# Local-attention stacks: where the gelus, the first gating product and one softmax stand in the order of the work

### Which function is being tuned?

```python
for i in range(DEPTH):                       # 6 layers, 16 heads of 64, windows of 32
    x = attn_layer(shift_tokens(x), Wqkv[i], q_scale[i], k_scale[i], Wo[i]) + x
    x = ffn_layer(shift_tokens(x), ln_g[i], ln_b[i], W1[i], b1[i], W2[i], b2[i]) + x
# attn_layer: q, k l2-normalised, rotated; softmax over own window of 32 keys and the one before
#   attn = softmax(where(mask, -big, q @ k2.T * 8)); out = attn @ v2; return out @ Wo
# ffn_layer:
xn = (x - mu) / sqrt(var + 1e-5) * g + bln
a, gate = split(xn @ W1 + b1, 2)             # 341 columns each
return a * gelu(gate, approximate=False) @ W2 + b2
```

### Which lines change?

It moves operations within the in-order programs of four engines and adds none. Scalar engine: at k = 0 the first gelu stands ahead of the values' copy and the second right behind it; at k = 1 the third gelu stands ahead of the copy of qT; the exponentials of the tile whose scores are made at k = 0 are taken one step later, after the table is loaded back at k = 1. VectorE: the sum and the inverse of that tile follow in step k = 1, between the add of the output and the second rotation. GpSimd: at k = 1 the first `add_parts` stands ahead of the product with the inverse. TensorE: the first gating product stands ahead of the scores at k = 0; at k = 1 the transposes of the probabilities stand behind the two `up` products.

```diff
--- before.py
+++ after.py
@@ -421,6 +421,8 @@
 
             def step(t):
                 s, k, i, o, p, m = t.s, t.k, t.i, t.o, t.p, t.m
+                if t.front and k == 1:
+                    add_parts(i, 0)
                 if t.out:
                     wait(pool, inv_ready, o + 1)
                     pool.tensor_tensor(probs[:, p, :, :], probs[:, p, :, :],
@@ -430,8 +432,9 @@
                     wait(pool, xg_ready, m + 1)
                     pool.tensor_tensor(xn[:, :], xn[:, :], ln_gb[:, m // B, 1:2].to_broadcast([P, S]),
                                        ALU.add).then_inc(xn_ready, 1)
+                if t.front and k != 1:
+                    add_parts(i, 0)
                 if t.front:
-                    add_parts(i, 0)
                     norm_qk(i, 0)
                     add_parts(i, 1)
                     norm_qk(i, 1)
@@ -508,6 +511,10 @@
                     rotate(s, k, 0)
                 if t.add:
                     add_output(w, t.ws, (k + 1) % TPB)
+                if t.out and k == 1:
+
+                    sum_probs(o, p)
+                    inverse(o)
                 if t.front:
                     turn_pairs(s, k, 1)
                 if t.mlp and k == 2:
@@ -524,7 +531,7 @@
                     wait(dve, g_full, 3 * m)
                     dve.scalar_tensor_tensor(out=xn[:, :], in0=ps_m[0][:, :], scalar=ln_gb[:, m // B, 0:1],
                                              in1=rstd[:, :], op0=ALU.mult, op1=ALU.mult).then_inc(xg_ready, 1)
-                if t.attend:
+                if t.attend and k != 0:
                     sum_probs(a, 1 - p)
                 if t.mlp and k == 2:
                     wait(dve, down_full, m + 1)
@@ -575,6 +582,10 @@
                 act.activation(hidden[0:n, c, :], ps_m[c % 2][0:n, :], ACT.Gelu,
                                bias=b_1[0:n, m // B, 3 + c:4 + c]).then_inc(gelu_ready, 1)
 
+            def exp(a, pa):
+                wait(act, diff_ready, a + 1)
+                act.activation(probs[:, pa, :, :], probs[:, pa, :, :], ACT.Exp).then_inc(exp_ready, 1)
+
             def step(t):
                 s, k, i, a, o, w, p, m = t.s, t.k, t.i, t.a, t.o, t.w, t.p, t.m
                 if t.add:
@@ -585,13 +596,16 @@
                 if t.front:
                     square(i, 0)
                     square(i, 1)
+                if t.mlp and k == 1:
+                    gelu(m, 2)
                 if t.attend:
                     wait(act, qT_full, a + 1)
                     wait(act, s_full, a)
                     act.activation(qT[:, :, :].rearrange("p c t -> p (c t)"), ps_t[:, :], ACT.Copy).then_inc(qT_ready, 1)
                 if t.mlp and k == 1:
-                    gelu(m, 2)
                     act.preload_act_table_set("natural_log_exp_and_others")
+                if t.out and k == 1:
+                    exp(o, p)
                 if t.attend:
                     wait(act, kT_full, a + 1)
                     wait(act, s_full, a)
@@ -619,6 +633,8 @@
                                    ACT.Copy).then_inc(pT_ready, 1)
                 if t.front:
                     rnorm(i, 1)
+                if t.mlp and k == 0:
+                    gelu(m, 0)
                 if t.front:
                     wait(act, v_full, 2 * i + 2)
                     if k > 0:
@@ -627,12 +643,10 @@
                         wait_spread(act, s - 1, 3)
                     act.activation(v_rows[:, p, :, :].rearrange("p u x -> p (u x)"), ps_f[:, :],
                                    ACT.Copy).then_inc(v_ready, 1)
-                if t.attend:
-                    wait(act, diff_ready, a + 1)
-                    act.activation(probs[:, 1 - p, :, :], probs[:, 1 - p, :, :], ACT.Exp).then_inc(exp_ready, 1)
                 if t.mlp and k == 0:
-                    gelu(m, 0)
                     gelu(m, 1)
+                if t.attend and k != 0:
+                    exp(a, 1 - p)
 
             act.preload_act_table_set("natural_log_exp_and_others")
             normed.scalar(act)
@@ -747,6 +761,10 @@
                     wait(pe, rotated, 2 * i + 1)
                     project(s, k, 2)
                     project(s, k, 3)
+                if t.mlp and k == 0:
+                    wait(pe, xn_ready, m + 1)
+                    wait(pe, w12_loaded, 48 * (m + 1))
+                    gate(m, 0)
                 if t.mlp and k == 2:
                     wait(pe, hid_ready, 3 * m + 1)
                     up(m, 2)
@@ -763,14 +781,11 @@
                     wait(pe, x1_ready, w + 1 if t.add else STEPS)
                     wait(pe, x_ready, B + m)
                     pe.matmul(ps_m[1][:, :], mean[:, :], squares_m[:, :], start=True, stop=True).then_inc(var_full, 1)
-                if t.out:
+                if t.out and k != 1:
                     wait(pe, p_ready, o + 1)
                     wait(pe, kT_ready, a + 1 if t.attend else STEPS)
                     turn_probs(o, p)
                 if t.mlp and k == 0:
-                    wait(pe, xn_ready, m + 1)
-                    wait(pe, w12_loaded, 48 * (m + 1))
-                    gate(m, 0)
                     wait(pe, x1_ready, w + 1 if t.add else STEPS)
                     gate(m, 1)
                 if t.mlp and k == 1:
@@ -778,6 +793,10 @@
                     up(m, 0)
                     wait(pe, x1_ready, w + 1 if t.add else STEPS)
                     up(m, 1)
+                if t.out and k == 1:
+                    wait(pe, p_ready, o + 1)
+                    wait(pe, kT_ready, a + 1 if t.attend else STEPS)
+                    turn_probs(o, p)
                 if t.front:
                     wait(pe, rotated, 2 * i + 2)
                     project_v(s, k, 0)
```

### Where does the old version spend its time?

The page is one execution under the profiler, slowest core; times in us unless marked ns, Lnnn a source line. Parts: engine busy times, 40 slices in busy tenths (PEclk is TensorE's granted clock), DMA queues, the critical chain, the costliest instruction groups (busy, mean ns, idle before and its releaser), DMA issues. The chain is left out here.

```text
span 4276.0 us, 163724 instructions
## 1 busy us (share of the span) xinstructions
PE 4018.9 (94%) x70752; PEld 2743.3 (64%) x70752; DVE 2977.6 (70%) x4823; ACT 2687.0 (63%) x4781; POOL 2204.2 (52%) x1306
## 2 busy tenths in 40 slices
PE   7999799999999999999689999999999999977959
PEld 5777466666666666666456666666666666666746
DVE  5666677777777777777467777777777777555444
ACT  5666566667666666676367666676666666633343
POOL 1000566666666666666066666666666666421313
PEclk9999899999999999999799999999999999988979
DMA  1000244343444343443034343433443434200000
GB/s 60 22 21 20 82 115 114 98 115 103 104 108 114 100 112 99 112 109 83 23 102 114 101 111 98 113 105 102 108 114 101 111 101 111 66 6 3 1 4 11
DMA packets 234226, 352.20 MB, mean 82 GB/s; under 512 B 35776, under 2 KB 116272, under 8 KB 227376
## 3 DMA queue, kind: packets, MB, share of 16 engines
q1 hardware_dynamic: 233520, 341.82, 30.0%
HBM read 139.30 MB, written 1.05 MB: 33 GB/s over the span
## 5 line engine op out<-in xcount | busy, mean ns | idle before, releaser
L413 POOL TENSOR_TENSOR ffn_qk<-ffn_cos_part,ffn_sin_part 128x1024 f32<-128x1024 f32 x384 | 904.6, 2356 | 343.1 <-DVE ffn_sin_part L458 343.1
L419 POOL TENSOR_TENSOR ffn_qk<-ffn_qk,ffn_norms 128x1024 f32<-128x1024 f32 x384 | 731.2, 1904 | 315.2 <-ACT ffn_norms L569 307.1
L453 DVE TENSOR_TENSOR ffn_cos_part<-ffn_ps_f,all_table 128x1024 f32<-128x1024 f32 x384 | 470.1, 1224 | 525.5 <-ACT ffn_squares L558 525.5
L647 PE MATMUL ffn_ps_f<-ffn_w_qk,ffn_R 128*128 128x512 f32 x1536 | 749.4, 611 | 11.3 <-DVE ffn_sin_part L458 6.9
L426 POOL TENSOR_TENSOR ffn_probs<-ffn_probs,ffn_inv_sum 128x1024 f32<-128x1024 f32 x192 | 365.6, 1904 | 456.4 <-DVE ffn_inv_sum L495 456.4
L558 ACT ACTIVATE ffn_squares<-ffn_ps_f 128x512 f32<-128x512 f32 x768 | 451.5, 598 | 81.6 <-PE ffn_ps_f L647 80.9
L458 DVE TENSOR_TENSOR ffn_sin_part<-ffn_ps_f,all_table 128x512 f32<-128x512 f32 x768 | 490.8, 680 | 0.0
L695 PEld LDWEIGHTS ffn_ps_t<-ffn_probsT,ffn_values 64*64 64x64 f32 x24576 | 376.6, 135 | 146.1 <-issue 106.5
L465 DVE TENSOR_REDUCE ffn_sum_sq<-ffn_squares 128x16 f32<-128x1024 f32 x384 | 463.9, 1208 | 0.0
L657 PEld LDWEIGHTS ffn_ps_t<-all_ident,ffn_qk 128*128 128x128 f32 x3072 | 350.6, 141 | 144.9 <-issue 141.7
L657 PE MATMUL ffn_ps_t<-all_ident,ffn_qk 128*128 128x128 f32 x3072 | 399.7, 273 | 29.4 <-ACT ffn_oT L583 24.6
(11 more groups left out here) (356 smaller groups left out, 6560.6 us busy)
## 6 DMA issues: line engine op xcount, KB each, us to landing
ffn_values<-ffn_v_rows SPq DMA_DIRECT2D x1248, 128.0 KB, 2.4
ffn_w_qk<-in_Wqkv SPq DMA_DIRECT2D x48, 1024.0 KB, 5.2
ffn_values<-ffn_v_rows SPq DMA_DIRECT2D x576, 64.0 KB, 2.0
ffn_w_v<-in_Wqkv SPq DMA_DIRECT2D x48, 512.0 KB, 5.9
ffn_w_o<-in_Wo SPq DMA_DIRECT2D x48, 512.0 KB, 4.9
ffn_w<-in_W SPq DMA_DIRECT2D x48, 341.0 KB
attn_a_w_pair<-in_a_qkv SPq DMA_DIRECT2D x32, 192.0 KB, 2.3
ffn_w<-in_W SPq DMA_DIRECT2D x48, 128.0 KB
```

What stands on the lines that cost most here:

```text
L413: pool.tensor_tensor(qk[:, g, :], cos_part[:, :], sin_part[:, :], ALU.add).then_inc(summed, 1)
L419: pool.tensor_tensor(view, view, norms[:, g, :].unsqueeze(2).to_broadcast([P, HEADS, DH]), ALU.mult).then_inc(qk_ready, 1)
L453: dve.tensor_tensor(cos_part[:, :].rearrange("p (h e) -> p h e", e=DH), ps_f[:, :].rearrange("p (h e) -> p h e", e=DH), cos, ALU.mult)
L647: pe.matmul(ps_f[:, 512 * (c % 2):512 * (c % 2) + 512], R[:, s % B, P * k:P * k + P], w_qk[:, s % 2, 512 * c:512 * c + 512], start=True, s ...
```

### What were the times without the change?

| | |
|---|---|
| median of 3 runs | 4280.3 us |
| the profiled execution's own time, and its span | 4277.73 us, 4276.0 us |
| TensorE busy | 4018.9 us (94%) |
| VectorE, ScalarE, GpSimd busy | 2977.6, 2687.0, 2204.2 us (70%, 63%, 52%) |
| TensorE busy in a stretch of 1200 us inside the second stack (2200 to 3400) | 1180.96 us, granted clock 1.00 |
| TensorE idle ahead of the transposes of L657, all of it; ended by the copy of oT (L583) | 29.4 us; 24.6 us |

### Faster or slower?

The edit saved 0.76% of the run time.

The changed kernel takes 4246.39 us (median of 4 runs, 4245.01 to 4252.12) against 4281.37 us before (median of 4: the three runs above and one more). The ratio is 0.9924, 95% interval [0.9912, 0.9936]: 35 us less, by the interval 27 to 38 us. The profiled execution's span fell from 4276.0 to 4244.1 us, 31.9 us.

What follows compares the result with a forecast made beforehand. The prediction took TensorE to bound the kernel. Up to 46 us won from the waits for oT, less 17 us for the late values' copy, was put at net 28 us less: 4252 us, range 4234 to 4272 us.

Steps and rivals of the forecast that it cites:

- it loses 0.95 us by waiting for the scalar engine: Second tile, once per sequence: transposes wait for the copy of oT; up to 0.95 us for each of 48 sequences, 46 us.
- moving the exponentials out of the stretch before the copy of oT: Scalar engine, second tile: exponentials go behind the table's load back, so oT is copied sooner; part of the 46 us gain.
- a key copy that holds back the scores: Second tile: key copy behind the exponentials, expected in time; if late, about 4300 us; slower had chance 0.08.
- the ways to the other side: Second tile: deferred softmax over 1 us late for its transposes, or key copy late; about 4300 us, slower 0.08.
- The first gelu ahead of the values' copy frees time: Scalar engine: table load and one gelu go ahead of the values' copy, part of the gain of up to 46 us.
- gives back 0.35 us per sequence, 17 us: Values' copy ends 1.2 us later behind table load and gelu; projections wait about 0.35 us, 17 us in all.
- its delay of 0.94 us: Gating product ahead of the scores delays the probabilities' transposes by 0.94 us, leaving 0.69 us of the scalar engine's idle time.
- First and last sequences gain nothing: Both stacks: first and last sequences, without gating products, were forecast to gain nothing.
- The forecast sum of 28 us: Whole kernel: the forecast net gain, 28 us less, giving 4252 us; faster by over 0.2% had chance 0.78.

### Why the prediction came out right, and where its reasons did not

The prediction was 4252 us, range 4234 to 4272; the kernel took 4246.39 us, 35 us less than before. Time and direction held. The main cause is in step k = 1, the second of the four steps of a sequence, which fell from 17.28 to 16.35 us: TensorE no longer waits there for the scalar engine's copy of oT, nor for the copy of the keys behind it. Three moves of the scalar engine's work share in this: the first tile's exponentials one step later (17.28 to 17.04 us), the third gelu ahead of the copy of the queries (to 16.65 us) and the first gelu ahead of the values' copy (to 16.35 us). The forecast time came out close in part by luck, as the sum below shows. Point by point:

- **TensorE bounds the stacks, and once per sequence, in step k = 1, it loses 0.95 us by waiting for the scalar engine.** Right. That step became 0.93 us shorter; times the 46 waits that the trace listed this would be 43 us. By the means of the 44 full sequences it is 39 us.

- **The gain comes from moving the exponentials out of the stretch before the copy of oT, and a gelu with its table load ahead of the values' copy.** This account is incomplete. Deferring the softmax alone left the time at 4278.02 us (ratio 1.0001 [0.9991, 1.0011]): the waits for oT fell from 24.6 to 2.8 us, and waits of 28.2 us for the key copy took their place, because third gelu (0.67 us), table load (1.28 us) and exponentials (1.06 us) then stood in one row ahead of that copy. Step k = 1 took 17.04 us. With the early gating product kept as well, the kernel took 4263.82 us; with the third gelu then also ahead of the copy of qT (the turned queries) k = 1 took 16.65 us and the kernel 4245.73 us, as fast as the whole change. The first gelu ahead of the values' copy brought k = 1 from there to 16.35 us. The prediction named a key copy that holds back the scores among the ways to the other side, and said that it arrives in time. In the changed kernel it does (0.5 us of waits). But that hangs on the third gelu's move, which the prediction did not count.

- **The first gelu ahead of the values' copy frees time.** Beside the early gating product it does nothing in sum: it buys 0.30 us at k = 1 and pays 0.30 us at k = 0, and without it the kernel took 4245.73 us. Put ahead without the third gelu it did not help either: 4271.23 us (ratio 0.9981 [0.9971, 0.9991]), against a ratio of 0.9972 [0.9962, 0.9983] without it. With the gating product back behind the scores the values' copy is in time in spite of it, but the stalls described below are back (k = 0 is 15.60 us); that kernel took 4248.3 us. So there are two ways to the whole gain from the deferred softmax and the third gelu: with the first gelu ahead, or with the early gating product.

- **The values' copy comes late and gives back 0.35 us per sequence, 17 us.** Right in kind and nearly in size: 0.30 us per sequence by the distances between starts (15.66 against 15.36 us), 14 us. The trace lists 10.3 us of it as idle time. The cause was right too: with the gating product back behind the scores, the waits for that copy fell from 14.8 to 4.5 us. The table load's price in it was 1.28 us. The Trainium skill, ScalarE: Activation LUTs, section "What ACT_TABLE_LOAD costs", gives about 1283 ns for the load and about 1380 ns more for a drain. The trace agrees on the load; it shows no drain: the first gelu starts 0.02 us after the load's end, and the load 0.02 us after the norms. Here the measurement decides: the switch cost 1.3 us.

- **The early gating product only delays other work.** The prediction counted its delay of 0.94 us and no gain. That gain was missing. Ahead of the 256 short instructions of the scores the product removes the stalls that TensorE had inside them (9.7 us listed before, 0.9 us after), and alone it made the kernel 18 us faster (4259.52 us, ratio 0.9958 [0.9944, 0.9972]). In the whole change this is worth about nothing: without it the kernel takes 4248.3 us, with it 4246.39, and the two ratios' intervals overlap. The reason is the point above: the first gelu ahead and the early gating product, together, make the values' copy late, and k = 0 is back at 15.66 us.

- **First and last sequences gain nothing.** They lose. With the softmax deferred, GpSimd's product of the probabilities comes later. The first sequences of a stack have no gating products and the last no projections to cover it: TensorE waits 8.5 us in all for that product (3.1 us at the end of each stack) and 2.7 us for the copy behind it. Every kernel with the deferral shows 8.2 to 8.5 us of the first wait; the kernel before and the one with the gating product alone show none. The waits cost more than their own length, since the granted clock of TensorE fell to 0.50 with the long one (for 10 us at the end of the first stack, 7 us at that of the second): the product with the values took 3.64 instead of 2.07 us. From the projections of its last tile to the last transposes of the output, the first stack took 70.1 us (61.3 before) and the second 67.4 us (62.9 before), 13 us more together.

The sum, from the two profiled executions: from the first to the last projections that follow a product with the values, TensorE needs 1480.2 + 1478.9 us in the two stacks, where it needed 1498.9 + 1500.6 us. That is 40.5 us less: 39 us at k = 1 and about 2 us at k = 0 (the stalls' gain less the values' copy's loss, by the means of both stacks), less small losses. The ends lose 13 us, which leaves 27 us. The other 5 us between the two spans (31.9 us) lie outside these stretches, nearly all in stages that the change does not touch. The forecast sum of 28 us came close because a gain it left out (the stalls, some 16 us) and a loss it left out (the ends, 13 us) nearly cancel; that is luck.

Not tried: the deferred softmax and the third gelu ahead without either the first gelu or the gating product; the third gelu ahead without the deferral, so it is not shown what that move is worth alone; and the new order on GpSimd and TensorE at k = 1, which stood in every kernel with the deferral. What makes TensorE stall inside the scores stays open.

### What carries over to other kernels?

When one engine's in-order stretch holds up another, taking an operation out of it pays only if the place it lands in has idle time; look at the next copy behind the one that was late, since here the wait moved there (24.6 us for oT became 28.2 us for the keys). Put such an operation where the engine waits for another's product anyway: the same gelu cost 0.4 to 0.6 us per sequence more behind the copy of qT than ahead of it. The gains of two moves need not add: the early gating product took 0.3 us from k = 0 only where the first gelu was not ahead of the values' copy as well. And look at the ends of a pipeline, where less work covers a later result: here they cost 13 us of 40.

### What was unexpected of the hardware?

TensorE stalled inside a run of 256 short instructions (128 matmuls, `64*32 64x64` in the profile, and their weight loads) with nothing awaited that the profile shows. It calls this "issue" and lists 21 times, 9.7 us; 20 of them are in step k = 0. There the run begins some 7 us after the end of another of 128 short matmuls (the product with the values), and it is the only step in which no product of the feed-forward part stands between the two. One such product of about 0.95 us put ahead of the run, without any other change, left 2 times and 0.6 us. The step's length spread from 15.35 to 16.36 us in the first stack with the stalls; with the product ahead it was 15.36 or 15.37 us in 21 of 22 sequences. That the instructions' supply runs short would fit this, but no run isolates it.

The granted clock of TensorE did not follow the waits alone. At the end of the first stack it fell to 0.50 inside a wait of 3.07 us and stayed there for 10 us, in which TensorE was idle for 1.11 us more. It also fell for about 3 us behind a wait of 1.41 us (at 2000 us); in the kernel before the same wait of 1.41 us, and one of 2.47 us, left it at 1.00. What decides is not shown.
